# Local attention: negative maximum added on VectorE while it empties PSUM, one in-place exponential on ScalarE, and a new step order

**Profile.** How to read it: one execution, slowest core, us unless ns; L and a number is a source line. 1 busy time by engine, 2 the same in 40 slices (tenths; PEclk the granted TensorE clock), 3 DMA queues, 4 the chain that set the end, 5 groups by cost and what they waited for, 6 DMA issues and landing times.

```text
span 2729.9 us, 46387 instructions
## 1 busy us (share of the span) xinstructions
PE 1945.9 (71%) x17137; PEld 1064.3 (39%) x17137; DVE 1618.5 (59%) x2700; ACT 1394.0 (51%) x1894; POOL 690.4 (25%) x836
## 2 busy tenths in 40 slices
PE   5647686786868777686867878687777868677656
PEld 2231344443433434433443344434344344333434
DVE  6345556657477665756566574766657565665333
ACT  3425563655646555464645555464645646465323
POOL 0000323204141232313242041412323132411431
PEclk7766798898988899898988979788997979888777
DMA  3000000000000000000000000000000000000000
GB/s 109 1 4 1 1 2 5 1 6 1 1 5 1 6 1 5 1 1 6 1 5 1 6 1 1 5 1 6 1 5 1 1 6 2 1 1 5 1 1 5
DMA packets 20865, 14.58 MB, mean 5 GB/s; under 512 B 6819, under 2 KB 19469, under 8 KB 20621
## 3 DMA queue, kind: packets, MB, share of 16 engines
q1 hardware_dynamic: 20621, 11.32, 1.4%
HBM read 9.21 MB, written 2.10 MB: 4 GB/s over the span
## 4 chain that ended last, share of the span: by engine, by line
PE 37%; issue 20%; DVE 18%; ACT 11%; DVEq 5%; POOL 3%; ACTq 3%; POOLq 2%; DMA 0%; SPq 0%
PE ring L1075 8%; PE pv_bank L1155 6%; ACT fbig L569 5%; DVE neg_max L914 4%; PE ring L1131 3%; PE ring L1142 3%; ACT lprob L569 3%; DVE lneg L999 2%; ACTq L699 2%; PE ring L1293 2%; PE ring L1247 2%; PE ring L1331 2%; PE ring L1367 2%; PE ring L1175 2%; PE ring L1319 2%
## 5 line engine op out<-in xcount | busy, mean ns | idle before, releaser
L569 ACT ACTIVATE fbig<-ring 128x1024 f32<-128x1024 f32 (+5 forms) x696 | 726.4, 1063 | 440.0 <-PE ring L1121 144.3
L914 DVE TENSOR_REDUCE neg_max<-ring 128x2 f32<-128x1024 f32 x512 | 608.7, 1219 | 288.1 <-PE ring L1121 148.8
L569 ACT ACTIVATE bbig<-ring 128x1024 f32<-128x1024 f32 x192 | 190.7, 1034 | 253.2 <-PE ring L1075 213.8
L525 POOL TENSOR_TENSOR lrn<-lss,neg_half 128x16 f32<-128x16 f32 x64 | 201.0, 3141 | 462.8 <-DVE lss L979 458.0
L1155 PE MATMUL pv_bank<-fbig,v_aug 128*9 128x512 f32 x2048 | 288.3, 637 | 37.4 <-ACT fbig L569 36.8
L1131 PE MATMUL ring<-fbig 51*128 51x512 bf16 (+1 forms) x1024 | 224.8, 447 | 121.4 <-ACT lprob L569 45.0
L1142 PE MATMUL ring<-fbig 51*128 51x512 bf16 (+1 forms) x1024 | 212.9, 417 | 68.3 <-ACT fbig L569 28.7
L1075 PE MATMUL ring<-ident,bbig 128*128 128x128 f32 x585 | 108.0, 341 | 185.7 <-DVE bbig L988 167.4
L529 POOL TENSOR_TENSOR bbig<-bbig,rot_s 128x256 f32<-128x256 f32 x256 | 195.9, 795 | 0.0
L569 ACT ACTIVATE lprob<-ring,lneg 128x128 f32<-128x128 f32 x512 | 139.0, 383 | 110.4 <-DVE lneg L999 108.5
L469 POOL TENSOR_TENSOR rstd<-mv,neg_half 128x4 f32<-128x4 f32 x48 | 55.2, 1149 | 549.7 <-DVE mv L795 549.7
(11 more groups left out here) (159 smaller groups left out, 3473.5 us busy)
## 6 DMA issues: line engine op xcount, KB each, us to landing
x_next<-in_x SPq DMA_DIRECT2D x8, 256.0 KB, 2.9
out<-res SPq DMA_DIRECT2D x8, 256.0 KB, 2.9
wl_qkv<-in_wl_qkv SPq DMA_DIRECT2D x1, 1536.0 KB
w<-in_w SPq DMA_DIRECT2D x1, 682.0 KB
rot_c<-in_rot_c SPq DMA_DIRECT2D x2, 256.0 KB
rot_s<-in_rot_s SPq DMA_DIRECT2D x2, 256.0 KB
wl_o<-in_wl_o SPq DMA_DIRECT2D x2, 256.0 KB
part<-in_alibi_b SPq DMA_DIRECT2D x1, 256.0 KB, 5.0
```

Of the source, the lines that this page charges most:

```text
L525: G.tensor_tensor(lrn[:, t, :], lss[:, t, :], neg_half[:, 0:16], ALU.pow).then_inc(lrn_ready, 1)
L569: return nc.scalar.activation(dst, src, func, **k)
L914: release(V.tensor_reduce(neg_max[:, g, t, 2 * pr:2 * pr + 2], take(a, "s1", *i)[:].rearrange("p (m s) -> p m s", m=2), op=ALU.max, axis=A ...
```

**Old kernel.**

| What | Value |
| --- | --- |
| Time, median of 3 | 2725.95 us |
| Profiled execution, its own time | 2731.67 us |
| Its span | 2729.9 us |
| Busy: PE, DVE, ACT, POOL | 71%, 59%, 51%, 25% |
| Busy in 333 to 656 us, one turn of BOTH (323 us): PE, DVE, ACT | 240.20, 204.44, 177.57 us |
| Granted TensorE clock, mean | 0.86 of full speed |
| Chain that ended last: PE, issue, DVE, ACT | 37%, 20%, 18%, 11% |
| of it: `lneg` (DVE), `lprob` (ACT), `neg_max` (DVE) | 2%, 3%, 4% |

**Reference program.**

```python
x = L0_attn_x                                        # 8 x 512 x 128
x = _layernorm(x + _L0_attn_ref(x, ...))             # "front" of the kernel
x = _layernorm(x + _L0_ffn_ref(x, ...))              # front
x = _layernorm(x + _L1_attn_ref(x, ...))             # front
x = _layernorm(x + _L1_ffn_ref(x, ...))              # "back": two layers, 8 heads of 64, window 64
...
def local_attention(q, k, v):                        # per window of 64 queries, keys of two windows
    ...
    sim = jnp.einsum('bhwid,bhwjd->bhwij', bq, bk)
    mask = (i < j) | (i > j + WINDOW) | (j == -1)
    sim = jnp.where(mask, -jnp.finfo(sim.dtype).max, sim)
    attn = jax.nn.softmax(sim, axis=-1)
    out = jnp.einsum('bhwij,bhwjd->bhwid', attn, bv)
```

**Patch.** VectorE reduces the scores to the negative maxima, then reads the PSUM tile a second time, adds the broadcast maxima, writes the sum to `lprob` in SBUF and releases the ring tile. ScalarE then makes one exponential of 1024 columns in place in `lprob`. A new semaphore, `lexp_ready`, tells TensorE that the probabilities are there. The heads lie in `lprob` in the order of the PSUM tile, so the transposes pick them by another index. Both order strings are new.

```diff
-BOTH_ORDER = ("0001000110000000000010010010102101000201000010002010002000000010200021020010000200020022000020002000"
-              "2200320030300300303033030010110000001100101001020010000220010010200001000102000010200020000000020100"
-              "00020200200000000020000000003000000200020020203030030003003303003303")
-LAST_ORDER = ("1111111121122111222211222222232233333333111111111121212122221122222222323333333333")
+BOTH_ORDER = ("0100100010001000000100010000100100000122010010000200111020002002020010000200202000200020000200200020"
+              "0032003003000030300333031000110000000000010100110000100110001020201000020010220000000210000000000000"
+              "20012022000002000020002020020003002000000030000030000033003303003033")
+LAST_ORDER = ("1111111121112211122221222232222233333333111111121111221112222122223222223333333333")
...
+        lexp_ready = sem("lexp_ready")
...
                     if kind == "sc":
-                        o = take(*L, "sc", t)
                         act.wait_ge(lneg_ready, n * 8 + l * 4 + t + 1)
-                        for h in range(LH):
-                            c = 512 * (h % 2) + P * (h // 2)
-                            j = 4 * (h % 2) + h // 2
-                            last = copy(lprob[:, t % 2, h, :], o[:, c:c + P], ACT.Exp, bias=lneg[:, t, j:j + 1])
-                        release(last, *L, "sc", t)
+                        copy(lprob[:, t % 2], lprob[:, t % 2], ACT.Exp).then_inc(lexp_ready, 1)
...
                     if kind == "sc":
-                        V.tensor_reduce(lneg[:, t, :], o[:].rearrange("p (h k) -> p h k", k=P), op=ALU.max, axis=AX,
-                                        negate=True).then_inc(lneg_ready, 1)
+                        heads = o[:].rearrange("p (h k) -> p h k", k=P)
+                        V.tensor_reduce(lneg[:, t, :], heads, op=ALU.max, axis=AX, negate=True)
+                        dve.drain()
+                        release(V.tensor_tensor(lprob[:, t % 2], heads, lneg[:, t, :].unsqueeze(2).broadcast_to([P, LH, P]), ALU.add), *L, "sc", t)
+                        dve.drain().then_inc(lneg_ready, 1)
...
                     elif kind == "pt":
-                        o = claim(*L, "pt", t, after=[(*L, "sc", t)])
+                        o = claim(*L, "pt", t)
+                        pe.wait_ge(lexp_ready, n * 8 + l * 4 + t + 1)
                         for h in range(LH):
-                            last = transpose(o[:, h * P:(h + 1) * P], lprob[:, t % 2, h, :])
+                            last = transpose(o[:, h * P:(h + 1) * P], lprob[:, t % 2, 4 * (h % 2) + h // 2, :])
```

**Predicted.** Bound by hand-overs between engines in one order of steps and three PSUM tiles, no engine full. Gains of 31 us (release) and 2 us (order) against costs of 20 us (VectorE) and 5 us (probabilities) gave 2718 us, range 2682 to 2757.

**After the run.** Run time went up by 1.8%.

The changed kernel takes 2775.25 us, the median of 4 runs (2766.09 to 2779.94), beside 2726.22 us before. The ratio is 1.0177, with a 95% interval of 1.0146 to 1.0207: 49 us slower. The forecast was 2718 us, with an upper bound of 2757.

The account below looks back on a forecast made before the run.

Parts of the forecast that it names:

- a quarter of VectorE's 80 us on the path: VectorE's second pass, about 1.25 us in 64 steps: a quarter of 80 us lengthens the path, costing 20 us.
- 31 us for the early release: PSUM tile freed 1.1 us earlier per step: 28 TensorE waits for a tile shorten, gaining 31 us.
- 5 us for later probabilities: TensorE's transposes: probabilities ready 0.2 us later, on 23 waits, costing 5 us.
- 2 us for the new order: Both order strings: placing the steps for the changed durations gains 2 us.
- The turn: One turn of the interleaved front and back, taken as 323 us, with TensorE busy 240 us.
- The way to the other side: Front's reductions into neg_max queue behind the second pass: 2756 us; slower by over 0.2% had chance 0.37.
- ScalarE's saved work: Exponentials: one of 1024 columns replaces eight activations per step, so ScalarE loses 73 us of work.

Follow-up runs that it names:

- the narrow pass in the old order: Changed operations with both old order strings, VectorE's second pass cut to 128x64 elements and the exponential making ones; 2700.55 us, ratio 0.9901 to the kernel before.

**Why the prediction was wrong.**

**Main cause.** The added 1024-wide pass of VectorE delays everything that is queued behind it. A kernel as before, but with an idle VectorE reduction of the same size put behind each of the 64 local maxima, took 1.6% longer, 44 us, although the probabilities came and the tile was released as early in each step as before. TensorE's waits, added up, grew by 36 us in it, and by 35 us with the changed operations in the old order. That kernel took 53 us more than the one before, and the whole change costs 49 us. Cutting only the added pass to 64 columns (and with it 1.0 us of the wait for the probabilities and for the tile) took 54 us off the changed kernel. How these 54 us divide between VectorE's time and the later hand-over was not measured in the new order; the idle reduction was run in the old order only.

**What bounds the kernel: right in kind, incomplete.** The prediction said that no engine is full and that hand-overs and the three PSUM tiles set the pace. The mean granted clock was 0.86 in both kernels, so it does not explain their difference. Among the hand-overs VectorE's matter most of those that were tried: its added time cost 44 us, a release 1.1 us later cost 3 us. "Perfetto Trace Analysis" in the Trainium skill, section "Identifying the Most-Contended Engine", ranks Vector, Scalar and GPSIMD by occupancy, but judges TensorE by its weight loads and by MFU, the share of its peak rate that its matmuls use, instead of its matmul time. Of the busy times before, VectorE's is the largest by that measure (59%, ScalarE 51%, weight loads 39%; the MFU is not worked out here). The idle reduction's 44 us agree that VectorE's time counts; no run slowed another engine for comparison.

**The failed step: a quarter of VectorE's 80 us on the path, 20 us.** Both factors were too small. In the step that was followed the pass holds VectorE for 2.73 - 1.14 = 1.59 us, in 64 steps an estimated 102 us, since the two drains around it cost 0.36 us beside its 1.23 us. And of VectorE's added time six tenths reached the end: 72 us of delay by the idle reduction cost 44 us. 102 us at that rate make an estimated 62 us, against 53 measured for the operations in the old order. The quarter had been taken from VectorE's 18% of the chain of waits and work that ended last. A share of the chain says what holds the path now; it doesn't say how quickly an engine with little slack takes it over when it is slowed. With the idle reduction VectorE's share rose to 21%, as in the changed kernel.

**The second failed term: 31 us for the early release.** The release came early nearly as forecast (2.5 us after the reduction starts, instead of 3.5). With the changed operations in the old order and the release taken back, TensorE's 28 waits for the tile were 31 us longer, as counted, but the time rose by only 3 us, within the spread of the runs. The total of TensorE's waits rose by 3.5 us, since its waits for `neg_max` were 26 us shorter. A wait that was shortened had mostly been replaced by another. In the new order this was not tried.

**5 us for later probabilities: not isolated.** A step without a wait got 0.2 us longer (3.67 us from the start of the reduction to the end of the exponentials, 3.49 before), as forecast, though both are 0.2 us shorter than forecast, as the hand-over to ScalarE took 0.1 us and not 0.3. No run changes this lateness alone. An estimate: the narrow pass in the old order won 78 us. Six tenths of its 64 us of VectorE's time are 39 us of that, and the other 39 go with probabilities and tile that come 1.0 us earlier in each step. At the same rate 64 x 0.18 = 12 us of lateness cost about 7 us. With it the estimates come to 62 + 7 - 3 = 66 us, above the 53 measured, so they are no more than sizes.

**2 us for the new order: the size held, by luck.** With the changed operations the new strings bring 4 us, less than the spread. With the old operations they cost 79 us, and with the narrow pass 21 us. Seen from the other side, in the new order the changed operations are 30 us faster than the old ones, although they are 53 us slower in the old order; there is no split of the 49 us into operations and order that holds both ways. The new order moves TensorE's waits: those for GpSimd's product in the feed-forward rose from 73 to 152 us, with the old and the changed operations alike, and those for VectorE's product `bbig` fell from 167 to 75 and 78 us. Why the same strings cost so differently remains open.

**The turn.** The prediction took 323 us for one turn of the seven in which a front and a back run together. A turn is 317.3 us before; no term of the sum used it.

**The way to the other side** was named in the prediction: the front's reductions queue behind the second pass, half of VectorE's 80 us comes onto the path and the early release brings half, 2756 us. A larger share of VectorE's time is what happened, six tenths of 102 us, with almost no gain from the early release. That it comes in through the front's reductions into `neg_max` is not shown: TensorE's waits for them were 53 us before, 49 with the idle reduction and 67 with the changed operations in the old order, while those for `bbig`, also of VectorE, rose from 167 to 180 and 183 us.

**ScalarE's saved work** was correctly sized (139.0 us of exponentials before, 67.7 after), and the sum gave it no time of its own. ScalarE's waits for VectorE before the exponentials rose by as much, from 108.5 to 185.9 us. No run shows what the saved work alone is worth.

**What to carry to other kernels.**

When work moves from one engine to another, price it by start-to-start distances in the receiving engine's queue, drains included. Do not price it by that engine's share of the chain: here six tenths of the added time came through, where the share had suggested a quarter. A cheap test is an idle instruction of the same length put on the engine that would receive the work; it gave 44 us here, where the changed operations cost 53, without the change being built. The total of waits that a release shortens is not its gain: 31 us of waits were worth 3 us. And an order of steps has to be measured with each set of operations: the same strings brought 4 us with one set and cost 79 us with another.

**What the runs showed of the hardware that was not expected.**

In the new order, VectorE's copies of 512 bf16 columns within SBUF take 513 ns in the mean instead of 285. The copies that lie under GpSimd's products, four in each turn, take 0.7 to 0.8 us each, and the others are unchanged. Copies before, then copies after with GpSimd at the same time:

```profile
299.65 0.89 DVE L351 COPY aug<-fbig 128x512 bf16<-128x512 bf16 x4
```

```profile
301.25 2.99 DVE L352 COPY aug<-fbig 128x512 bf16<-128x512 bf16 x4
304.16 0.48 DVE L352 COPY aug<-part 128x512 bf16<-128x512 bf16 x2
```

```profile
300.67 3.42 POOL L530 TENSOR_TENSOR bbig<-bbig,rot_s 128x256 f32<-128x256 f32 x4
311.58 2.76 POOL L530 TENSOR_TENSOR bbig<-bbig,rot_s 128x256 f32<-128x256 f32 x4
```

Four copies took 0.89 us before and 2.99 us beside four GpSimd products; the copies of `part`, which ran once GpSimd was done, took 0.48 us for two. GpSimd's products are slower too, 3.42 us for four beside the copies and 2.76 us for the next four, beside which VectorE copies nothing. The Trainium skill, "SBUF — State Buffer", section "Who interferes with whom", says that a VectorE copy in a 2-port mode (one that also uses the ports shared with GpSimd) and a GpSimd instruction take the shared ports one at a time, the whole instruction long. The trace agrees, with about one GpSimd product (3.42 / 4 = 0.86 us) to each copy; the mode itself is not in the trace. VectorE's busy time is 27.5 us larger with the new order even with the old operations (1646.0 against 1618.5 us), of which these copies are 14. No run here changed the copies alone, so their cost in time is not shown.
